# Row-sum reciprocals stored and spread from ScalarE's DMA queue, with groups, loads and shift samples placed at other ticks

## The edit

The store and the load of the reciprocals move from SyncE's stream to ScalarE's: the load at the start of a tick, the store at its end. The load stands 5.0 us after the store in the list's own time (6.0 or 3.5 before), and GpSimd's multiplication 10 to 16 us after (16 or 11 before). Keys and values of windows 2 and 3 stand in the second and first superblock of the window before (in the seventh before), queries and output tiles move to match, and the loads of transposed x stand earlier. The shift's second half (`spread`) stands 6 ticks into a superblock for superblocks 16 and on (4 before). The four loads of each `wp` slot stand in one tick each, and the second head's `blend` three ticks earlier.

```diff
@@ first_fill
     if w == 1:
-        share = [0, 3, 3, 3, 3, 4, 0, 0]
-        out = {0: queries_of(7, 1), 6: [("K", 0, 2), ("V", 0, 2)]}.get(p, [])
-        later = queries_of(0, 2) + queries_of(2, 2) if p == 6 else queries_of(1, 2) + queries_of(3, 2)
+        share = [0, 2, 3, 4, 4, 3, 0, 0]
+        out = {0: queries_of(7, 1), 1: [("K", 0, 2), ("V", 0, 2)]}.get(p, [])
+        later = queries_of(0, 2) + queries_of(1, 2) if p == 6 else queries_of(2, 2)
...
     if w == 2:
         share = [0, 3, 3, 3, 3, 4, 0, 0]
-        first = {0: queries_of(4, 2), 1: queries_of(5, 2), 2: queries_of(6, 2), 3: queries_of(7, 2),
-                 6: [("K", 0, 3), ("V", 0, 3)] + queries_of(0, 3),
-                 7: queries_of(1, 3) + queries_of(2, 3)}.get(p, [])
+        first = {0: queries_of(3, 2) + [("K", 0, 3), ("V", 0, 3)], 1: queries_of(4, 2), 2: queries_of(5, 2),
+                 3: queries_of(6, 2), 4: queries_of(7, 2), 6: queries_of(0, 3) + queries_of(1, 3),
+                 7: queries_of(2, 3)}.get(p, [])
@@ the list of ticks
-        TICKS[_at + (4 if _u >= 8 else 1)].tags.insert(0, ("spread", _u + 1))
+        TICKS[_at + (1 if _u < 8 else 4 if _u < 16 else 6)].tags.insert(0, ("spread", _u + 1))
@@ reciprocals
-    do(max(_i + 1, at_time(start(_i) + (6.0 if _n < 56 else 3.5))), ("rb", _n))
-    NORM_TICK[_n] = at_time(start(_i) + (16.0 if _n < 56 else 11.0))
+    do(max(_i + 1, at_time(start(_i) + 5.0)), ("rb", _n))
+    NORM_TICK[_n] = at_time(start(_i) + (16.0 if _n < 56 else 12.0 if _n < NB1 else 10.0 if _n >= NB - 4 else 14.0))
@@ loads and blend
-            do(MID0 + 11, ("weights", _l))
+            do(MID0 + 8, ("weights", _l))
...
-    do(sb_tick(9 + _i, 3), ("x", 2, _i))
-    do(sb_tick(14 + _i, 3), ("x", 3, _i))
+    do(sb_tick([6, 7, 7, 8][_i], [2, 0, 2, 1][_i]), ("x", 2, _i))
+    do(sb_tick(10 + _i, 3), ("x", 3, _i))
...
-        do(GROUP_TICK[("v", H - 1, _e)] + 1, ("wp", _e, _i))
+        do(GROUP_TICK[("v", H - 1, _e)] + 1 + _i, ("wp", _e, _i))
...
-        do(HEAD_TICK[0] - 1, ("blend", 1))
+        do(HEAD_TICK[0] - 4, ("blend", 1))
@@ ScalarE (the same two functions leave SyncE's stream)
+                def store_sums(n):
+                    seen.wait_ge(misc_out, MISC_NO[("rowsum", n)])
+                    s.dma_start(rr_d[n, :].rearrange("(b j) -> b j", b=16),
+                                recip[n % 2][:, :]).then_inc(rec_out[n % 2], 16)
+
+                def load_sums(n):
+                    seen.wait_ge(rec_out[n % 2], 16 * (n // 2 + 1))
+                    if n >= N_RB:
+                        seen.wait_ge(norm_done, n - N_RB + 1)
+                    s.dma_start(rb[n % N_RB][:, :],
+                                rr_d[n:n + 1, :].broadcast_to([128, 512])).then_inc(rec_in[n % N_RB], 16)
...
                 for tick in TICKS:
                     waiting, older, evicted = older, evicted, []
+                    for what in tick.todo:
+                        if what[0] == "rb":
+                            load_sums(what[1])
...
                     for gi in waiting:
                         square(gi)
+                    for what in tick.todo:
+                        if what[0] == "rr":
+                            store_sums(what[1])
```

More of the change, by code:

```diff
@@ L1186, in _ @@
                 seen = Once(y)
[L1188 to L1198, removed]
                 def turn_values(group):
@@ L1257, in _ @@
                     for what in tick.todo:
[L1258 to L1262, removed]
+                        if what[0] == "vturn":
                             turn_values(what[1])
```

## What the kernel has to compute

```python
q, k, v = split(x @ Wqkv.T + b)            # 16 heads of q (128 wide), one k, one v
p   = softmax(causal(q @ k.T / sqrt(128)))
x   = layernorm(x + (p @ v) @ out_w.T + out_b)
f   = x @ (Wa * col_scale)                 # q, k, v of 16 heads; the last 8 columns of q and k
                                           # change places where w_rec > 0.1 fails
p   = softmax(causal(q2 @ k2.T / sqrt(128)))
out = layernorm(x + (p @ v2) @ Wp)
```

## Where the time went without the edit

| | |
|---|---|
| times of 3 runs, us | 2033.96 median, 2023.21 to 2095.26 |
| profiled execution, us | 2031.69 |
| its span (slowest core), us | 2030.2 |
| spans of the 8 cores, us | 2007.1 to 2030.2 |
| mean granted TensorE clock of the cores | 0.979 to 0.985 |
| TensorE matmul busy | 1908.2 us, 94% |
| VectorE, ScalarE, GpSimd busy | 51%, 46%, 21% |
| chain that ended last | TensorE 80%, DMA 10% |

### Its profile

How to read it: one execution, slowest core, us unless ns; L and a number is a source line. 1 busy time by engine, 2 the same in 40 slices (tenths; PEclk the granted TensorE clock), 3 DMA queues, 4 the chain that set the end, 5 groups by cost and what they waited for, 6 DMA issues and landing times.

```text
span 2030.2 us, 29599 instructions; the slowest of 8 cores (2007.1 to 2030.2 us)
## 1 busy us (share of the span) xinstructions
PE 1908.2 (94%) x9069; PEld 870.6 (43%) x9252; DVE 1037.9 (51%) x1641; ACT 935.2 (46%) x1260; POOL 419.0 (21%) x526
## 2 busy tenths in 40 slices
PE   6997988999999799989999999999999999899996
PEld 2443443444444344434444444444444444344442
DVE  0323773778798787334454444444444445443332
ACT  1333543656677563134445554545455545532221
POOL 1233332222322112011121122111211221210000
PEclk9998998999999999999999999999999999999998
DMA  9798769847853836563223223323222232853342
GB/s 149 128 156 139 158 145 172 142 104 150 155 95 63 107 91 184 107 141 56 56 49 61 53 53 63 57 54 53 51 60 54 52 63 51 168 143 148 146 164 86
DMA packets 126937, 209.33 MB, mean 103 GB/s; under 512 B 80576, under 2 KB 80576, under 8 KB 118464
## 3 DMA queue, kind: packets, MB, share of 16 engines
q0 software_dynamic: 24192, 88.09, 26.9%
q1 hardware_dynamic: 102592, 119.33, 22.8%
HBM read 227.57 MB, written 42.21 MB: 133 GB/s over the span
## 4 chain that ended last, share of the span: by engine, by line
PE 80%; DMA 10%; issue 3%; DVE 3%; POOL 2%; ACT 1%; SPq 1%; another core or an unknown queue 0%; DVEq 0%; ACTq 0%; POOLq 0%
PE pj L699 60%; PE s_ps L712 9%; PE c_ps L725 9%; DMA rr_res<-recip 3%; DMA rb<-rr_res 3%; DMA xw<-xT 2%; DMA xb_res<-z 1%; PE misc L761 1%; DVE acc L944 1%; DMA ws<-wq 1%; PE misc L745 1%; DVE z L1009 0%; POOL ctx L1102 0%; POOL small L1109 0%; DVE acc L923 0%
## 5 line engine op out<-in xcount | busy, mean ns | idle before, releaser
L839 ACT ACTIVATE pt<-s_ps,mbias 128x1024 bf16<-128x1024 f32 (+1 forms) x608 | 621.0, 1026 | 430.3 <-PE s_ps L712 408.5
L699 PE MATMUL pj<-x2T,ws 128*128 128x512 bf16 x3008 | 711.3, 381 | 10.6 <-DVE ws L1028 5.7
L699 PEld LDWEIGHTS pj<-x2T,ws 128*128 128x128 bf16 x3072 | 293.4, 98 | 345.8 <-issue 17.8
L725 PE MATMUL c_ps<-pt,v 128*128 128x512 bf16 (+3 forms) x1171 | 329.2, 360 | 25.9 <-POOL pt L1080 19.1
L699 PE MATMUL pj<-xw,ws 128*128 128x512 bf16 x1126 | 283.3, 392 | 35.7 <-DMA xw<-xT 19.8
L944 DVE TENSOR_TENSOR acc<-acc,pt 128x1024 f32<-128x1024 f32 x216 | 270.9, 1254 | 29.5 <-ACT pt L839 21.1
L699 PE MATMUL pj<-wo,ctx 128*128 128x512 bf16 x1001 | 248.2, 384 | 4.0 <-POOL ctx L1102 1.9
L699 PE MATMUL pj<-wp,ctx 128*128 128x512 bf16 x1003 | 223.8, 382 | 5.6 <-POOL ctx L1102 4.7
L1102 POOL TENSOR_TENSOR ctx<-cf,rb 128x512 bf16<-128x512 f32 x128 | 171.8, 1343 | 156.5 <-DMA rb<-rr_res 155.9
L899 DVE RECIPROCAL recip<-misc 16x32 f32<-16x32 f32 x128 | 44.0, 344 | 306.7 <-PE misc L761 291.7
L699 PEld LDWEIGHTS pj<-xw,ws 128*128 128x128 bf16 x1152 | 111.5, 100 | 168.6 <-issue 53.6
(11 more groups left out here) (68 smaller groups left out, 1033.4 us busy)
## 6 DMA issues: line engine op xcount, KB each, us to landing
rb<-rr_res SPq DMA_DIRECT2D x128, 256.0 KB, 4.1
ws<-wq POOLq DMA_DIRECT2D x56, 512.0 KB, 9.2
z<-x SPq DMA_DIRECT2D x16, 1024.0 KB, 6.6
x_res<-z SPq DMA_DIRECT2D x16, 1024.0 KB, 4.9
ws<-wqk POOLq DMA_DIRECT2D x32, 512.0 KB, 5.7
z<-x_res SPq DMA_DIRECT2D x16, 1024.0 KB, 4.9
out<-z SPq DMA_DIRECT2D x16, 1024.0 KB, 3.9
xw<-xT POOLq DMA_DIRECT2D x16, 512.0 KB, 14.9
```

Source lines behind the costliest of these rows:

```text
L699: ins = t.matmul(pj[gi % 2][:, :], lhs, rhs, start=(c == 0), stop=(c == NCH - 1))
L725: ins = t.matmul(c_ps[:, q0:q0 + n], vb[:, c * 128:(c + 1) * 128], pt[g % N_PT][:, o:o + n], start=(st.first and m == 0), stop=(st.last an ...
L839: s.activation(pt[g % N_PT][:, 0:o + n], s_ps[g % 2][:, 0:o + n], AF.Exp, bias=mbias[sid % 4][:, :]).then_inc(exp_done, 1)
```

## On the chip

New time over old: 1.015, so slower.

| | before | after |
|---|---|---|
| median time, us (4 runs each) | 2033.05 | 2062.86 |
| ratio of times, 95% interval | | 1.015 [1.0085, 1.0214] |
| profiled execution, us | 2031.69 | 2066.1 |
| its span (slowest core), us | 2030.2 | 2064.6 |
| spans of the 8 cores, us | 2007.1 to 2030.2 | 2024.1 to 2064.6 |

The kernel became slower by 1.5%. TensorE's matmuls take nearly as long as before (2.9 us more), so of the 34.4 us between the two spans 31.5 are idle time of TensorE: 2064.6 - 1911.1 = 153.5 us against 122.

A forecast was written before the change was run, and what follows sets the result against it. The prediction took TensorE as the bound, matmuls filling 94% of the span, with only its 122 us idle and the slower clock winnable: 2034 - 35 (waits) - 10 (clock) + 5 (new waits) = 1994 us, between 1968 and 2028.

The forecast's parts named there:

- the term for new waits: ScalarE waiting in order for the store and GpSimd's earlier multiplication, and x loaded while DMA is busy: 5 us taken off.
- Waits for GpSimd's mask mostly go, 20 us: TensorE's waits for the mask, 19.1 us in the first attention and 5.3 in the second: most gone, about 20 us.
- Two waits for weights go with the keys and values out of the seventh superblock, 9 us: Seventh superblock, DMA 0.95 busy: thinner demand removes its two waits for weights, about 9 of 14.9 us.
- The earlier blend takes its wait of 5.7 us: TensorE's one wait for the blend, 5.7 us, goes when the blend stands earlier.
- On ScalarE's queue the store no longer stands behind SyncE's transposes: Reciprocals' store and load leave SyncE's queue with its transposes, where the store held the load up to 19.7 us.
- The clock gives back 10 us: Two stretches at clock 0.87 and 0.88 lose about 6 us each; 10 us counted as won for all stalls together.
- The strongest way to the other side: Store lands as slowly on ScalarE's queue and ScalarE stands still: 2045 us; chance of slower by over 2% was 0.08.

## Looking back

### Why the prediction was wrong

The main cause: the load of the reciprocals, once it is ScalarE's, makes ScalarE stand in program order until their store has landed in DRAM. On the slowest core ScalarE waited 97 us for that, and TensorE waited 52 us for ScalarE (1.5 us before). With store and load put back into SyncE's stream and all else as changed, TensorE's waits for ScalarE were 1.5 us again and the kernel took 2039.7 us, a ratio of 1.0037 [1.0003, 1.0072] to the kernel before, against 1.015 [1.0085, 1.0214] for the whole change. With the load alone put back, the store staying on ScalarE, it was 1.0051; the move of queue alone, in the kernel before, gave 1.008 [1.0038, 1.0121]. By these ratios the queue makes up between a half (0.8 of 1.5%) and three quarters (1.5 less 0.37%) of the slowdown, an estimate.

The step that failed is the term for new waits: the prediction counted 5 us for all of them, from no row, and on the slowest cores they came to 64 us (50 for ScalarE, 14 for x).

Point by point:

- *Waits for GpSimd's mask mostly go, 20 us.* Right: 24.4 us became 8.1 on the slowest cores, 16 us; with the queue moved alone the mean over the cores fell from 15.9 to 10.4.
- *Two waits for weights go with the keys and values out of the seventh superblock, 9 us.* Right: both are gone, 14.9 us in all became 5.9, and the stretch from 306 to 357 us has 47.0 us of matmuls instead of 41.8.
- *The earlier blend takes its wait of 5.7 us.* Right, but a wait of 4 us for the last transposed tile appeared a little later, so that under 2 us were won by it.
- *On ScalarE's queue the store no longer stands behind SyncE's transposes.* Wrong where it matters. The store landed little sooner: its median went from 3.7 to 2.9 us on the slowest cores, but its longest was 16.9 to 21.8 us on the cores before and 11.9 to 28.9 after. In the longest case SyncE's queue, with a transposing transfer in it, took 87% of the 16 engines. With these transfers made plain copies, that wait of ScalarE fell from up to 24.2 us to at most 2.9.
- *New waits of ScalarE and for x cost 5 us.* Wrong, and this is the term that turned the sign. Waits for ScalarE came to 50 us more and those for x to 13.5 us more, on the slowest cores. The prediction had a figure for the first in hand: SyncE had waited 368 us for the same store, up to 19.7 at once. On SyncE such waits cost less: with the load put back there it stood 804 us (on the slowest core), and TensorE waited 1.5 us for ScalarE and 91.6 us in all (means over the cores; 107.9 after the change). On ScalarE the next instruction is an eviction or an exponential, and in the longest case TensorE stood 23.4 of ScalarE's 24.2 us. That earlier loads of x meet a busy DMA was said; the new waits for x came only with both parts of the change (31.7 us in the mean, 18 with either the places or the queue put back, 19.3 before).
- *The clock gives back 10 us.* Wrong: in the two stretches that it named the granted clock rose, from 0.87 to 0.97 and from 0.88 to 1.00, but between 180 and 235 us, with the new stalls, it was 0.80 instead of 0.88, and TensorE's matmuls took 2.9 us longer in all.
- *The strongest way to the other side.* The prediction named this very mechanism, a store just as slow and ScalarE standing still, and gave it 2045 us; the kernel took 2063. In its sum the mechanism stood only as a part of the 5 us. The chance of 8% was for slower by over 2%, which 1.5% is not, but the range ended at 2028.

The gains were there: over the 8 cores the waits for the mask, the weights, the blend, the output projections' context and VectorE's reciprocals fell by 30 us in the mean. The new waits (33 us for ScalarE, 12 for x, 4 for the last transposed tile) came to 49.

The Trainium skill says both halves of this on its page "DMA: Bandwidth & Descriptors". Under "Issuing engines are not separate DMA queues" and "Rules for kernel authors" it states that transfers from the several issuing engines run on the same 16 DMA engines and interleave, so that spreading them saves only issue time; the longest landings above (21.8 and 28.9 us on the slowest cores) agree, while the median fell by 0.8 us. Under "Anatomy of one DMA — SWDGE (gpsimd) path", in a note on DMA engines that it does not limit to that path, it states that a wait on a semaphore happens on the issuing sequencer, before dispatch; ScalarE's 24.21 us of idle time ahead of the load agrees.

Open: what makes the kernel still 0.4 to 0.5% slower with the load on SyncE. With store and load, or the load alone, on SyncE, TensorE's waits for the mask were 32 us in the mean against 16 before; 11 and 14 us of them fell between 180 and 235 us (2 before), where the earlier loads of x stand and the DMA engines are about fully busy (shares of 0.90 to 1.03 on the cores). With groups and loads of x at their old places (and the reciprocals on ScalarE) the waits for x fell from 32 to 18 us, but the ratio of 1.0101 [1.0025, 1.0177] is not apart from the change's. Open too is why the waits for x grow only when its earlier loads and ScalarE's queue come together. Old places together with SyncE's queue for the load, and the other changes kept, were not tried. Nor were the shift's later half, GpSimd's earlier multiplication and the spaced `wp` loads tried by themselves.

### What to carry to other kernels

A transfer that needs an earlier transfer's landing carries a wait, and the wait stands in the stream of whichever engine issues it. Put it on the engine whose next instruction is needed last, and judge a move by the wait that the old engine shows (here 368 us, up to 19.7), not by the transfer's median or its issue time. Here another queue did not make the late stores land sooner while the DMA engines were full (up to 21.8 us before, 28.9 after); and a load moved further from its store traded that wait for others, as the buffers and readers behind it were late in turn (1.0104 of the time before).

### What the runs showed of the hardware

After the change a store of 2 KB landed 1.3 us after its issue at best, 2.9 us in the median and 28.9 us at worst on the slowest core. The worst fell beside a transposing transfer of 512 KB that took 39.8 us to land; the median of the 16 transposing transfers was 8.1 us. With plain copies in their place, 512 KB landed in 6.2 us in the median and 14.1 at most (again on the slowest core), and ScalarE's wait for the store in that stretch fell to at most 2.9 us.
